# A two-layer perceiver block: joined calls of P times V, down weights on ScalarE's queue, padding slots left out of the scatter

## What was changed

It does three things. The scatter gets a bounds check, so that slots with a row number past the last token are skipped. The loads of down weights from the second round on are issued by ScalarE, after it has copied out the result of the tile that used the buffer; SyncE no longer waits for that result. In the cross attention the turned P has two pairs of buffers in place of one; P times V of rounds 0 and 1 is done after round 1's list, that of rounds 2 and 3 at the end of the unit, and the transposes wait explicitly for the copies that free their PSUM banks.

```diff
@@ -226,7 +226,8 @@
         wkv_hi, wkv_lo = ([square(S_r, slot_at(i), NC) for i in ii] for ii in ((0, 2), (1, 3)))
         m = Arena(R0, 13400 - NC * D)
         wq1 = m.view(NC, D)
-        pTx = [S[:, 14200 + i * 4 * P:14200 + (i + 1) * 4 * P].rearrange("p (a b) -> p a b", a=4) for i in range(2)]
+        pTx = [[S[:, 14200 + i * 4 * P:14200 + (i + 1) * 4 * P].rearrange("p (a b) -> p a b", a=4)
+                for i in (2 * turn, 2 * turn + 1)] for turn in range(2)]
         mx4 = sb("mx4", [P, 2, 4])
         same_q = sb("same_q", [P, S1])
         own_head = sb("own_head", [P, 2, 2, HD])
@@ -1326,8 +1327,11 @@
 
             def turn_p(b, dc, p, tg):
 
+                u = 4 * b + dc
                 if tg == 0:
-                    pe.wait_ge(px_ready, 2 * (4 * b + dc) + p + 1)
+                    pe.wait_ge(px_ready, 2 * u + p + 1)
+                if u or tg:
+                    pe.wait_ge(ptx_dve if p else ptx_act, 4 * u + tg)
                 for i, kt in enumerate(KTS[tg]):
                     n = rows(kt)
                     last = nc.tensor.transpose(PS[0:n, 2 + p, i * P:(i + 1) * P],
@@ -1348,7 +1352,7 @@
                     for g in range(4):
                         c0 = 128 * (dc % 2) + HD * g
                         last = nc.tensor.matmul(PS[HD * g:HD * g + HD, 4, 0:S1], vx[hf][0:n, kt, c0:c0 + HD],
-                                                pTx[g // 2][0:n, i, S1 * (g % 2):S1 * (g % 2) + S1],
+                                                pTx[tg % 2][g // 2][0:n, i, S1 * (g % 2):S1 * (g % 2) + S1],
                                                 start=(kt == 0), stop=(kt == KT_N - 1))
                 if tg == 3:
                     last.then_inc(pvx_made, 1)
@@ -1378,8 +1382,9 @@
                 for w in share[0]:
                     token(b, dc, w)
                 for tg in range(4):
-                    if tg:
-                        pv(b, dc, tg - 1)
+                    if tg == 2:
+                        pv(b, dc, 0)
+                        pv(b, dc, 1)
                     turn_p(b, dc, 0, tg)
                     turn_p(b, dc, 1, tg)
                     if tg == 3:
@@ -1388,6 +1393,7 @@
                         token(b, dc, w)
                     if not more and tg < 3:
                         project(tg)
+                pv(b, dc, 2)
                 pv(b, dc, 3)
 
             pe.wait_ge(w_lo, 2)
@@ -1441,7 +1447,7 @@
                 for tg in range(4):
                     n, w = (P, 4 * P) if tg < 3 else (rows(KT_N - 1), P)
                     act.wait_ge(ptx_made, 8 * u + 2 * tg + 1)
-                    nc.scalar.copy(pTx[0][0:n, :, :].rearrange("p a b -> p (a b)")[:, 0:w],
+                    nc.scalar.copy(pTx[tg % 2][0][0:n, :, :].rearrange("p a b -> p (a b)")[:, 0:w],
                                    PS[0:n, 2, 0:w]).then_inc(ptx_act, 1)
                     if fetch and tg in (0, 3):
                         ctx_high(b + 1, tg)
@@ -1536,7 +1542,7 @@
                 for tg in range(4):
                     n, w = (P, 4 * P) if tg < 3 else (rows(KT_N - 1), P)
                     dve.wait_ge(ptx_made, 8 * u + 2 * tg + 2)
-                    nc.vector.tensor_copy(pTx[1][0:n, :, :].rearrange("p a b -> p (a b)")[:, 0:w],
+                    nc.vector.tensor_copy(pTx[tg % 2][1][0:n, :, :].rearrange("p a b -> p (a b)")[:, 0:w],
                                           PS[0:n, 3, 0:w]).then_inc(ptx_dve, 1)
                     if more and dc == 3:
                         set_mask(b + 1, tg)
@@ -1950,8 +1956,8 @@
                     sp.dma_start(wgu[k].rearrange("p c g i -> p (c g i)"),
                                  a["w_gu2"][ev, :, :].rearrange("e p n -> (e p) n")).then_inc(w_gu[k], 16)
                     if not isinstance(r, int):
-                        sp.wait_ge(y_made, i - NBUF + 1)
-                    elif k == 1:
+                        return
+                    if k == 1:
                         sp.wait_ge(sh_u, 2 * NT)
                     elif k >= 2:
                         sp.wait_ge(sh_d, 2 * NT + k - 3)
@@ -2017,7 +2023,8 @@
                     pool.wait_ge(scol_set, col_set)
                     pool.indirect_dma_start(out=acc[k % 2],
                                             out_offset=bass.IndirectOffsetOnAxis(ap=scol[:, k:k + 1], axis=0),
-                                            in_=yrow[k], in_offset=None, compute_op=ALU.add).then_inc(y_added[k % 2], 16)
+                                            in_=yrow[k], in_offset=None, bounds_check=T - 1, oob_is_err=False,
+                                            compute_op=ALU.add).then_inc(y_added[k % 2], 16)
 
                 first_pool(pool)
                 n = iterations(pool)
@@ -2150,6 +2157,15 @@
                         act.wait_ge(y_added[k % 2], 16 * (scatters_before(r - 1, k) + 1))
                     nc.scalar.activation(yrow[k], PS[:, 3, :], ACT.Copy, scale=w_tab[:, column(r, k)]).then_inc(y_ready, 1)
 
+                def load_down(r, k):
+
+                    e = act.value_load(eot_row[0:1, column(r, k)], min_val=0, max_val=E - 1)
+                    ev = bass.ds(e, 1)
+                    act.dma_start(wdn[k][:, 0:2, :].rearrange("p c n -> p (c n)"),
+                                  a["w_dna2"][ev, :, :].rearrange("e p n -> (e p) n")).then_inc(w_dn[k], 16)
+                    act.dma_start(wdn[k][0:96, 2, :],
+                                  a["w_dnb"][ev, :, :].rearrange("e p n -> (e p) n")).then_inc(w_dn[k], 16)
+
                 def step(r, k, final=False):
                     silu(r, k)
                     if not (final and k == NBUF - 1):
@@ -2158,6 +2174,8 @@
                         weights_high(*tile_after(*tile_after(r, k)))
                     if not (isinstance(r, int) and r == 0 and k == 0):
                         rows_out_copy(*tile_before(r, k))
+                        if not (final and k):
+                            load_down(*(tile_before(r + 1, k) if k else (r, NBUF - 1)))
 
                 first_act(act)
                 n = iterations(act)
```

## The program it belongs to

```python
# experts: 512 tokens, 64 experts of inner size 352, each token goes to 8 of them
def _mlp(x, gw, uw, dw):
    return jax.nn.silu(x @ gw.T) * (x @ uw.T) @ dw.T
...
expert_out = jax.vmap(lambda gw_, uw_, dw_: _mlp(x, gw_, uw_, dw_))(Wg, Wu, Wd)
routed = jnp.einsum('eth,te->th', expert_out, rw)      # rw is 0 but for the 8 chosen
shared = _mlp(x, Sg, Su, Sd)
out = (routed + shared).reshape(B, S, H)
...
# second cross attention: 64 queries, 1601 keys, 16 heads of 32
attn = jnp.einsum('bhqd,bhkd->bhqk', Q, K) * scale
attn = jnp.where(key_padding_mask[:, None, None, :], -jnp.inf, attn)
attn = jax.nn.softmax(attn, axis=-1)
out = jnp.einsum('bhqk,bhkd->bhqd', attn, V)
```

## The kernel as it stood

| | |
|---|---|
| time, median of 3 runs | 1721.61 us (1716.25 to 1722.59) |
| the profiled execution, its own time | 1717.77 us |
| its span | 1716.0 us |
| TensorE matmul (PE) busy | 1659.1 us, 97% |
| TensorE weight load (PEld) busy | 1355.0 us, 79% |
| VectorE (DVE) busy | 956.6 us, 56% |
| ScalarE (ACT) busy | 625.9 us, 36% |
| GpSimd (POOL) busy | 456.1 us, 27% |
| chain that ended last, by engine | PE 90%, ACT 3%, DVE 3%, DMA 2% |
| DMA queue of the loads (q1) | 196.29 MB, 32.3% of 16 engines |
| DMA queue of GpSimd (q0) | 25.19 MB, 6.9% |
| granted TensorE clock, mean | 0.994 |

### Profiler output for the unedited kernel

One profiled execution on the slowest core, in us unless ns is written; L12 is line 12 of the kernel. 1 busy time (PEld: TensorE's weight loads), 2 busy tenths in 40 slices (PEclk: granted clock), 3 DMA queues, 4 the chain that ended last, 5 costly groups with the idle time before them and its releaser, 6 DMA issues.

```text
span 1716.0 us, 34835 instructions
## 1 busy us (share of the span) xinstructions
PE 1659.1 (97%) x13781; PEld 1355.0 (79%) x13781; DVE 956.6 (56%) x2065; ACT 625.9 (36%) x844; POOL 456.1 (27%) x453
## 2 busy tenths in 40 slices
PE   8999999999999999899999999999999999999796
PEld 5665677777777777678888888888889898888583
DVE  3877576666666665544444444454454444544476
ACT  1232165555555555123324233342242422422122
POOL 3110345555555555211303003030030310300110
PEclk9999999999999999999999999999999999999998
DMA  8002499999999999301002001020020200202100
GB/s 296 13 12 107 156 334 341 350 345 345 348 344 339 341 347 313 101 1 54 30 1 78 6 29 51 6 78 6 1 78 6 78 6 1 78 1 80 75 2 25
DMA packets 68474, 223.25 MB, mean 130 GB/s; under 512 B 9010, under 2 KB 26674, under 8 KB 58496
## 3 DMA queue, kind: packets, MB, share of 16 engines
q1 hardware_dynamic: 54016, 196.29, 32.3%
q0 software_dynamic: 14336, 25.19, 6.9%
HBM read 208.07 MB, written 21.76 MB: 134 GB/s over the span
## 4 chain that ended last, share of the span: by engine, by line
PE 90%; ACT 3%; DVE 3%; DMA 2%; issue 1%; POOL 0%; SPq 0%; POOLq 0%; DVEq 0%; ACTq 0%
PE PS L1298 18%; PE PS L1289 16%; PE PS L2070 13%; PE PS L2093 9%; PE PS L1333 6%; PE PS L1316 5%; PE PS L1350 4%; PE PS L384 3%; PE PS L740 2%; PE PS L442 2%; PE PS L2054 1%; PE PS L405 1%; PE PS L756 1%; PE PS L2082 1%; PE PS L1371 1%
## 5 line engine op out<-in xcount | busy, mean ns | idle before, releaser
L1298 PE MATMUL PS<-S_r 128*128 128x256 f32 x2496 | 329.4, 287 | 1.9 <-DVE kh0l L1486 1.9
L1298 PEld LDWEIGHTS PS<-S_r 128*128 128x128 f32 x2496 | 305.4, 189 | 29.1 <-issue 24.7
L1289 PE MATMUL PS<-S_r 128*128 128x384 f32 (+1 forms) x1536 | 308.2, 350 | 0.0
L2070 PE MATMUL PS<-S_r,R_r 128*128 128x352 f32 x1152 | 298.1, 349 | 1.7 <-DVE R_r L2198 1.7
L1289 PEld LDWEIGHTS PS<-S_r 128*128 128x128 f32 x1536 | 266.8, 188 | 10.8 <-issue 3.0
L2070 PEld LDWEIGHTS PS<-S_r,R_r 128*128 128x128 f32 x1152 | 198.8, 188 | 20.8 <-issue 18.6
L1444 ACT COPY S<-PS 128x512 f32<-128x512 f32 (+1 forms) x128 | 64.4, 503 | 298.7 <-PE PS L1333 298.7
L1229 POOL COPY S<-qbd 128x128 f32<-128x128 f32 x32 | 9.4, 292 | 602.4 <-PE PS L1316 591.1
L1497 DVE CUSTOM_DVE_ANT_0 R<-PS,maskadd 128x384 f32<-128x384 f32 (+1 forms) x256 | 136.1, 569 | 26.8 <-PE PS L1316 24.6
L1933 DVE TENSOR_TENSOR R_r<-R,S_r 128x1408 fp32r<-128x1408 f32 x64 | 101.2, 1622 | 72.1 <-ACT S_r L1925 66.2
L1479 DVE TENSOR_TENSOR R<-PS,vbias 128x256 f32<-128x256 f32 (+1 forms) x208 | 87.9, 423 | 95.2 <-PE PS L1298 91.9
(11 more groups left out here) (260 smaller groups left out, 2477.1 us busy)
## 6 DMA issues: line engine op xcount, KB each, us to landing
R<-in_w_gu SPq DMA_DIRECT2D x34, 1408.0 KB, 16.6
R<-in_w_dna SPq DMA_DIRECT2D x50, 512.0 KB, 17.0
qbd<-in_w_gu SPq DMA_DIRECT2D x16, 1408.0 KB
S<-in_w_gu SPq DMA_DIRECT2D x16, 1408.0 KB
S<-in_ctxT SPq DMA_DIRECT2D x24, 768.0 KB, 4.6
R<-in_w_dnb SPq DMA_DIRECT2D x50, 192.0 KB, 18.6
xnT<-in_w_dna SPq DMA_DIRECT2D x16, 512.0 KB
S<-in_ctxT SPq DMA_DIRECT2D x8, 898.0 KB, 5.1
```

Of the source, the lines that this page charges most:

```text
L1289: last = nc.tensor.matmul(PS[:, bank, 0:n], w3[0][:, cc, f0:f0 + P], x3[i][:, cc, 0:n], start=(cc == 0 and w3 is wkv_hi and x3 is ctx_hi), ...
L1298: last = nc.tensor.matmul(PS[:, bank, 0:256], x3[need][:, cc, k0:k0 + P], w3[1][:, cc, f0:f0 + 256], start=(cc == 0 and w3 is wkv_hi and x ...
L2070: last = nc.tensor.matmul(PS[:, gu, 0:I], x3[:, c, :], w3[:, c, gu, :], start=(c == 0 and x3 is hi[0] and w3 is hi[1]), stop=(c == NC - 1 ...
```

## Forecast, written ahead of the run

The prediction took TensorE to bound both the routed experts and the second cross attention. From 1721.6 us it took 9 us for P times V and 5.5 us for the experts, giving 1707 us, range 1695 to 1718.

## On the chip

New time over old: 0.983, so faster.

The kernel with the change takes 1691.94 us (1690.02 to 1692.39, 4 runs), the kernel before beside it 1722.07 us (1716.25 to 1722.59, 4 runs): a ratio of 0.983, 95% interval 0.9808 to 0.9853, 30 us less. The profiled executions have spans of 1716.0 and 1690.4 us, 25.6 us apart; what follows divides these 25.6 us.

The account below looks back on a forecast made before the run.

Parts of the forecast that it names:

- 5.5 us for the experts: Routed experts: 4 us of TensorE's waits for turned hidden rows given back, plus 1 to 2 us at the scatter's end.
- In both stages TensorE is what bounds the kernel.: Routed experts and second cross attention: TensorE is the limit, busy 97% of the span, with 90% of the last-ended chain.
- TensorE hides nearly all of that lateness: 6.4 us of waits, I give 4 us back.: Experts: ScalarE waits 87.1 us for one buffer's weights, but TensorE only 6.4 us in 14 places; 4 us regained.
- a shorter last scatter: End of the experts: leaving out padding rows was to save 1 to 2 us.
- About 0.14 us of every call is a fixed part, 64 of them are 9 us.: P times V, cross attention: turning between 128- and 32-column weights costs 0.14 us per call; 64 fewer save 9 us.
- The new waits should cost nothing.: Cross attention: the transposes' waits are for copies that ended a few microseconds earlier, so no cost.
- About 2 us of ScalarE per tile fit in the time that it waited.: Experts: reading the expert number and issuing two transfers take ScalarE about 2 us per tile, within its 3 us wait.
- The feared slower kernel: Experts: issues delay SiLU and PSUM-freeing copies, TensorE loses 0.4 us in 64 tiles, 26 us; about 1738 us; slower 0.09.

## Looking back

### Why the prediction was right in its direction and wrong in its size

The forecast was 1707 us with a range of 1695 to 1718; the measured 1691.94 us lies under it. Both parts of the expected gain were there, and both were larger: 9 us were forecast for P times V and 5.5 us for the experts, 13.9 us and 13 to 14 us were measured, each part put in alone.

**The main cause** is two gains that add up, 30 us by the medians of 1722.07 and 1691.94 us. Joining calls of P times V (the attention weights P, turned on TensorE in four rounds, times the values) took 13.9 us from the time when it was put in alone, all in the cross attention. The experts, which had been held by their transfers as well as by TensorE, came down to TensorE's floor, the shortest time between two tiles, 7.20 us: the stage took 463.9 us before and 450.6 us after. There the bounds check that skips the padding rows of the scatter (slots that no token fills) took 14.4 us from the time when put in alone, and the loads of down weights on ScalarE's queue 13.2 us. These two remove the same stalls and do not add up: the stage took 451.8 us with the one, 453.7 us with the other and 450.6 us with both.

**"In both stages TensorE is what bounds the kernel."** For the experts this step failed. A tile moves 2112 KB of weights, 2.16 MB, and 25.19 MB / 64 = 0.39 MB by gather and scatter: 2.56 MB. On TensorE's floor of 7.20 us that needs 355 GB/s; the kernel before moved 342 GB/s in the body of the stage, with its DMA engines busy throughout (share 1.03 and 1.04). At that rate a tile takes 7.5 us, and only the lead of the first loads, for which four buffers were free, hid part of it. Without the padding rows a tile moves 2.43 MB, 337 GB/s on the floor, and 335 to 340 GB/s were moved. Leaving out 7.9 MB of down-weight rows in place of the padding rows put the stage on the floor just as well (450.0 us), at 332 to 336 GB/s. So the stage had two limits 4% apart, 7.20 us by TensorE and 7.5 us by the transfers as this kernel issued them. The 342 GB/s are no ceiling of the DMA engines: with the down weights on ScalarE's queue 354 and 350 GB/s were moved. The forecast had read that the transfers ran nearly without pause, and did not set bytes per tile against time per tile.

**"TensorE hides nearly all of that lateness: 6.4 us of waits, I give 4 us back."** This is the term that was mis-sized; 13.3 us came back. The recorded idle time of the matmuls is not the time that a late operand costs. In the kernel before (the row of 409.12 us is the down group of one tile):

```profile
403.97 2.64 ACT L1925 CAST S_r<-R 128x1408 fp32r<-128x1408 f32 x2 [3.93 <-DMA R<-in_w_gu]
...
405.37 3.16 DVE L1933 TENSOR_TENSOR R_r<-R,S_r 128x1408 fp32r<-128x1408 f32 x2 [3.35 <-ACT S_r L1925]
...
408.78 0.28 DVE L2208 COPY R<-PS 96x128 f32<-96x128 f32 x1
...
409.11 0.30 PEld L2093 LDWEIGHTS PS<-xnT,R 128*128 128x128 f32 x2 [0.73 <-DVE R L2208]
409.12 2.85 PE L2093 MATMUL PS<-xnT,R 128*128 128x512 f32 x6 [0.44 <-DVE R L2208]
```

Here the matmuls stood idle for 0.44 us and the weight load ahead of them for 0.73 us, and the period was 7.88 us (401.24 to 409.12) in place of 7.20 us; other tiles ran 7.3 to 7.6 us with no idle recorded. The periods of all tiles, summed over the floor, are 13 us longer before than after; the idle row gave half of it. Of the 13 us, one tile of 8.95 us waited 1.5 us for gathered rows, a wait that the forecast did not count. The chain of the lateness is in the rows: weights landed late, ScalarE's split (L1925) waited for them, VectorE's split (L1933) behind it stood ahead of its copy of the turned hidden rows (L2208), and TensorE waited for the copy. The 1 to 2 us that the forecast gave a shorter last scatter do not show: from the last down group to the first group of the cross attention it was 2.2 us before and after, and all the rest of the span is 0.4 us longer.

**"About 0.14 us of every call is a fixed part, 64 of them are 9 us."** That each call has a fixed cost was right, and its size was off. The 0.14 us shows again: two calls took 0.58 and 0.59 us, one joined call takes 1.03 us. But it was taken from a call's start to the next work's start alone. A whole stretch with the same matmuls ran 0.32 us shorter for one join, 0.26 to 0.33 us in other places; the value group that now runs into transposes and not into P times V is 0.09 us shorter, the transposes behind it 0.06 us. With the wait of the next step (6.2 us) given back, the 13.9 us measured are 20 us, 0.31 us for each of the 64 joins. The Trainium skill, "TensorEngine Tiling (Array Packing)", section Key Properties, says that a change of tiling mode drains TensorE; the 0.32 us saved where 128-column groups no longer enclose a 32-column call fits it, though no run here shows the drain by itself.

**"The new waits should cost nothing."** The named ones, of the transposes for the copies, did cost nothing: the recorded waits of the transposes were 4.9 us before and 4.4 us after. But the moved call had filled another wait: with the calls of the last two rounds joined the scores wait 0.77 us in each of 8 batches for VectorE, 6.2 us, which brings 20 us down to the 13.9 us measured. With only the calls of the first two rounds joined this wait is not there; the cross attention was 8.2 us shorter then and the kernel 7.1 us faster.

**"About 2 us of ScalarE per tile fit in the time that it waited."** They did, and were fewer: the two issues take 0.34 us each and are over 0.90 us after the copy ahead of them, SiLU behind them waits for TensorE, and with the down weights on ScalarE's queue and nothing else the kernel was 13.2 us faster. The feared slower kernel did not come.

**What stays open** is why ScalarE's queue helps with all bytes still moved. Issuing gate and up loads earlier on the one queue was not enough: that kernel moved 350 GB/s and held the floor for 33 tiles, then 337 GB/s, and its time did not change for sure (ratio 0.9988, 0.9969 to 1.0007). With two queues 354 and 350 GB/s were moved. The Trainium skill, "DMA: Bandwidth & Descriptors", section Rules for kernel authors, says that spreading transfers over issuing engines does not raise bandwidth. The first halves, 350 and 354, do not contradict it; the second halves, 337 and 350, differ, but each is one profiled execution. The profile does not show fuller DMA engines with the second queue, as their busy share was 1.03 and then 1.04 in all three kernels. It does show that ScalarE's waits for gate and up weights between 225 and 640 us, 161.7 us before, were 84.1 us with the earlier issue on one queue and none with two.

### What to carry to other kernels

Where DMA engines and an engine are both near full, divide bytes per step by the engine's own time for a step and compare that rate with the one moved: here 355 GB/s wanted and 342 moved pointed to a limit that the 97% of TensorE hid, and a run with fewer bytes confirmed it. Measure stalls as the period of a repeated step over its shortest period, not as recorded idle time; and two remedies for one stall are worth little more than one. When a call is moved, look at what it filled in its old place.

### What the runs showed that was not expected

The rate moved in the experts was not one fixed number: 342 GB/s before, 350 and then 337 GB/s with gate and up loads issued earlier, 354 and 350 GB/s with two queues, for the same bytes per tile and at the same busy share of the DMA engines. Skipped rows of an indirect DMA save bytes (25.19 to 16.83 MB on GpSimd's queue) but next to no time on GpSimd: its scatter instruction took 1602 ns before and 1600 ns with half of the rows skipped.
